# Attention with two passes of heads: probability buffers, the first-result load and the order of the second pass's products

**Profiler page.** One profiled execution on the slowest core, in us unless ns is written; L12 is line 12 of the kernel. 1 busy time (PEld: TensorE's weight loads), 2 busy tenths in 40 slices (PEclk: granted clock), 3 DMA queues, 4 the chain that ended last, 5 costly groups with the idle time before them and its releaser, 6 DMA issues.

```text
span 1616.9 us, 31138 instructions; the slowest of 8 cores (1559.2 to 1616.9 us)
## 1 busy us (share of the span) xinstructions
PE 1414.1 (87%) x8916; PEld 739.7 (46%) x8916; DVE 909.5 (56%) x1870; ACT 707.0 (44%) x1448; POOL 399.2 (25%) x797
## 2 busy tenths in 40 slices
PE   2678799999999899989999999956999899898984
PEld 1333344444444444445554555543555455555542
DVE  5563334456456541335566777742566777677753
ACT  3564312122121123335555555553566555656541
POOL 0011203222212212011114444451111243343321
PEclk8689899999999999989999999977999999999996
DMA  9989836899999669569999999987899999999862
GB/s 250 304 257 213 183 85 174 169 165 179 177 168 177 156 154 341 177 137 161 176 182 195 190 191 189 192 216 184 157 204 209 185 196 207 188 202 193 178 144 81
DMA packets 491132, 302.59 MB, mean 187 GB/s; under 512 B 420784, under 2 KB 431024, under 8 KB 488656
## 3 DMA queue, kind: packets, MB, share of 16 engines
q1 hardware_dynamic: 436912, 169.11, 57.6%
q0 software_dynamic: 41376, 106.23, 25.5%
q10 hardware_dynamic: 12672, 25.17, 5.4%
HBM read 155.34 MB, written 65.60 MB: 137 GB/s over the span
## 4 chain that ended last, share of the span: by engine, by line
PE 37%; SPq 21%; DMA 19%; issue 10%; DVE 8%; ACT 4%; DVEq 0%; POOL 0%; ACTq 0%; POOLq 0%
SPq L1918 20%; PE ps_all L555 14%; PE ps_all L821 10%; DMA work<-work 9%; DMA xu<-x_ext 3%; PE ps_all L748 3%; DMA xu<-wq 3%; DVE stat L925 2%; PE ps_all L712 2%; PE ps_all L659 2%; DMA kT_s<-work 2%; ACT work L1469 1%; PE ps_all L838 1%; PE ps_all L492 1%; PE ps_all L855 1%
## 5 line engine op out<-in xcount | busy, mean ns | idle before, releaser
L555 PE MATMUL ps_all<-w,work 128*128 128x512 bf16 x2304 | 525.0, 387 | 9.7 <-ACT work L1301 4.5
L1136 DVE TENSOR_REDUCE nm<-ps_all 128x1 f32<-128x1024 f32 (+7 forms) x288 | 292.8, 1017 | 156.1 <-PE ps_all L723 138.0
L555 PEld LDWEIGHTS ps_all<-w,work 128*128 128x128 bf16 x2304 | 227.2, 99 | 290.3 <-issue 34.3
L1469 ACT ACTIVATE work<-ps_all,nm 128x1024 bf16<-128x1024 f32 (+7 forms) x234 | 221.9, 948 | 223.7 <-DVE nm L1136 192.4
L821 PE MATMUL ps_all<-w,work 128*128 128x512 bf16 x1152 | 294.4, 388 | 24.4 <-DMA work<-oT_s 11.3
L659 PE MATMUL ps_all<-w,work 128*128 128x512 bf16 x1152 | 280.6, 389 | 3.4 <-DVE w L1116 3.4
L748 PE MATMUL ps_all<-w,work 128*128 128x128 bf16 x1856 | 137.7, 221 | 33.6 <-POOL work L1763 17.3
L821 PEld LDWEIGHTS ps_all<-w,work 128*128 128x128 bf16 x1152 | 106.4, 100 | 131.2 <-issue 38.5
L659 PEld LDWEIGHTS ps_all<-w,work 128*128 128x128 bf16 x1152 | 109.2, 100 | 121.5 <-issue 15.3
L925 DVE BATCH_NORM_STATS2 stat<-xu 128x6 f32<-128x512 f32 x192 | 128.6, 690 | 49.6 <-DMA xu<-x_ext 35.9
L748 PEld LDWEIGHTS ps_all<-w,work 128*128 128x128 bf16 x1856 | 120.2, 99 | 70.9 <-issue 39.2
(11 more groups left out here) (99 smaller groups left out, 1479.9 us busy)
## 6 DMA issues: line engine op xcount, KB each, us to landing
tab<-x_ext SPq DMA_DIRECT2D x72, 256.0 KB, 4.9
y<-work POOLq DMA_DIRECT2D x72, 256.0 KB, 4.8
xu<-x_ext SPq DMA_DIRECT2D x15, 1024.0 KB, 7.1
xu<-wq SPq DMA_DIRECT2D x13, 1024.0 KB, 8.2
w<-wk ACTq DMA_DIRECT2D x12, 1024.0 KB, 12.6
w<-wv ACTq DMA_DIRECT2D x12, 1024.0 KB, 8.0
unT_s<-work POOLq DMA_DIRECT2D x18, 512.0 KB, 6.5
kT_s<-work POOLq DMA_DIRECT2D x72, 128.0 KB, 2.6
```

The source lines that it names most:

```text
L555: i = e.matmul(K.bank(kv_bank(r)), K.unT[t % G][:, c * 128:(c + 1) * 128], K.w(w, qd, c), start=(c == 0), stop=(c == NCH - 1))
L1136: e.reduce_max(K.nm[:, n % 4:n % 4 + 1], reg[:, 0:128 * len(kv)], axis=AX, negate=True).then_inc(S.a_max, 1)
L1469: e.activation(p[:, 0:w], K.ps[:, (n % 2) * 1024:(n % 2) * 1024 + w], AF.Exp, bias=K.nm[:, n % 4:n % 4 + 1], accum_out=K.sums[:, n % 16:n ...
```

**Starting point.**

| | us |
|---|---|
| time, median of 3 runs | 1610.61 (1607.9 to 1618.12) |
| profiled execution's own time | 1618.46 |
| its span on the slowest core (core 4) | 1616.9 |
| spans of the even cores 0, 2, 4, 6 | 1604.1, 1585.0, 1616.9, 1599.8 |
| spans of the odd cores 1, 3, 5, 7 | 1572.6, 1569.7, 1567.6, 1559.2 |
| TensorE busy on core 4 | 1414.1 (87%) |
| VectorE, ScalarE, GpSimd busy | 909.5, 707.0, 399.2 |

**Reference program.**

```python
# x: (4, 4096, 2048) f32; wq, wk, wv, wo: (2048, 2048); 16 heads of 128
x = x + 0.5 * ffn(layernorm(x))
x = x + attn(layernorm(x))
x = x + 0.5 * ffn(layernorm(x))

def attn(h):
    q, k, v = split_heads(h @ wq), split_heads(h @ wk), split_heads(h @ wv)
    q, k = rotary(q), rotary(k)
    s = einsum('bhqd,bhkd->bhqk', q, k) * 128 ** -0.5
    s = where((k_pos > q_pos - 1024) & (k_pos <= q_pos), s, min)
    return merge(einsum('bhqk,bhkd->bhqd', softmax(s), v)) @ wo

def ffn(h):                       # 8 experts, rank 16, best 2
    w, sel = top_k(softmax(h @ gate_w.T), 2)
    combine = scatter(w / sum(w), sel)
    return einsum('ter,te,eor->to', einsum('td,erd->ter', h, lora_A), combine, lora_B) * 2
```

**Patch.** The 20 heads at the change of passes take their probability buffers from the same five in turn as the heads before them. The load of the first tile's `oT_s` and the last pieces of `wo` are issued earlier, and the store of the first pass's last result is issued later. In the second pass, the output products of steps 0 and 1 are split in another way around the norm transposes (`O_STEPS`), `pe_y_b` stands ahead of them, and so does the first `pe_av` of a tile step.

```diff
--- before.py
+++ after.py
@@ -421,7 +421,7 @@
     if n < tp[0]:
         return K.p[n % 5], K.t_p[n % 5], n // 5
     if n in tp:
-        return K.p[(n - tp[0]) % 3], None, None
+        return K.p[n % 5], None, None
     k = n - tp[-1] - 1
     return K.p[k % 3], K.t_r[k % 3], k // 3
 
@@ -432,10 +432,10 @@
     _, sem, k = p_slot(K, R, n)
     if n in tp:
         j = n - tp[0]
-        if j < 3:
-            e.wait_ge(K.t_p[j], 16 * count(tp[0], j, 5))
+        if j < 5:
+            e.wait_ge(K.t_p[n % 5], 16 * (n // 5))
         else:
-            p_transposed(e, K, R, j - 2)
+            p_transposed(e, K, R, j - 4)
     elif k >= 1:
         e.wait_ge(sem, 16 * k)
     elif n > tp[-1]:
@@ -877,6 +877,11 @@
     pe_y(e, K, s, 6 - s % 2)
 
 
+
+
+O_STEPS = ((0, 9, 14), (14, 14, 16), (0, 2, 9), (9, 11, 16), (0, 2, 9), (9, 11, 16))
+
+
 def pe_phase_b2(e, K, R):
     S = K.S
     for i in range(R.NQ + 4):
@@ -889,15 +894,17 @@
             if att:
                 pe_scores(e, K, R, a, h)
             pe_p(e, K, R, n - 2)
-            c0, c1, c2 = (9, 11, 16) if h % 2 else (0, 2, 9)
+            if y4 and h in (1, 3, 5) and i != R.NQ + 2:
+                pe_y_b(e, K, R, i - 4, h // 2 + 1)
+            if h == 1 and i <= R.NQ:
+                pe_av(e, K, R, a - 1, 2)
+            c0, c1, c2 = O_STEPS[min(h, 5)]
             if h < 6 and o2:
                 pe_o(e, K, R, i - 2, 1 + h // 2, c0, c1)
             if f3 and h < 2:
                 pe_x3(e, K, R, i - 3, h, n)
             if f3 and h == 2:
                 pe_gate_b(e, K, R, i - 3, n)
-            if y4 and h in (1, 3, 5) and i != R.NQ + 2:
-                pe_y_b(e, K, R, i - 4, h // 2 + 1)
             if h < 6 and o2:
                 pe_o(e, K, R, i - 2, 1 + h // 2, c1, c2)
             if h == 6 and o1:
@@ -913,8 +920,8 @@
             if h == 7 and i == R.NQ + 1:
                 for s in range(1, 4):
                     pe_y_b(e, K, R, R.NQ - 2, s)
-            if h in (1, 3) and i <= R.NQ:
-                pe_av(e, K, R, a - 1, h // 2 + 2)
+            if h == 3 and i <= R.NQ:
+                pe_av(e, K, R, a - 1, 3)
             if h in (5, 7) and att:
                 pe_av(e, K, R, a, h // 2 - 2)
 
@@ -1182,8 +1189,7 @@
         for sem in K.cast_q:
             e.wait_ge(sem, 8)
     if i == 1 and qd == 0:
-        for j in (3, 4):
-            e.wait_ge(K.t_p[j], 16 * count(tp_slots(R)[0], j, 5))
+        p_transposed(e, K, R, len(tp_slots(R)))
     if i >= 2:
         e.wait_ge(S.y_add, 4 * R.NT + g - 7)
     e.wait_ge(S.o_mm, g + 1)
@@ -1836,6 +1842,7 @@
                 pool_st_o(e, K, 2 * a - 3)
             if h == 1 and a == R.NQ - 1:
                 pool_qT(e, K, R, 0)
+                pool_oT(e, K, R, 0)
             if h == 2:
                 for m in plan[a]:
                     pool_k_load(e, K, R, m)
@@ -1883,7 +1890,7 @@
                 pool_mask(e, K, R, 8 * a + h - 2)
             if h == 0 and i == 0:
                 pool_st_o(e, K, 2 * R.NQ - 3)
-            if h == 0 and i == 1:
+            if h == 5 and i == 1:
                 pool_st_o(e, K, 2 * R.NQ - 1)
             if h == 1 and i + 1 < R.NQ:
                 pool_qT(e, K, R, i + 1)
@@ -1895,12 +1902,8 @@
                     pool_v_load(e, K, R, m)
             if h == 5 and i == 0:
                 pool_st_o(e, K, 2 * R.NQ - 2)
-            if i == 0 and h < 6:
+            if i == 0 and h < 7:
                 load_wo(e, K, R, 9 + h)
-            if i == 1 and h == 0:
-                load_wo(e, K, R, 15)
-            if h == 1 and i == 1:
-                pool_oT(e, K, R, 0)
             if h == 7 and 1 <= i < R.NQ:
                 pool_oT(e, K, R, i)
             if h % 2 == 0 and 0 <= i - 4 < R.NQ and i != R.NQ + 2:
```

**Estimate beforehand.** TensorE was taken to set the pace (94% busy from 1300 us on). Gains of 4.5 + 7 + 12 = 23.5 us, of which 22.5 were taken, gave 1588 us, range 1578 to 1600 us.

**Effect.** New time over old: 0.9945, so faster.

The changed kernel took 1609.91 us (median of 26 runs, 1594.91 to 1748.13); the kernel before, run beside it, took 1616.4 us (median of 26, 1603.22 to 1735.01). The ratio is 0.9945, with a 95% interval of 0.9919 to 0.9971: faster by 0.55%, about 8.9 us, where 22.5 us had been forecast. The medians hold executions in which one die ran at a lower clock; the ratio leaves them out.

What follows compares the result with a forecast made beforehand.

Steps and rivals of the forecast that it cites:

- seven ready products fill the wait, 0.8 us per tile step, 12 us in all: Second pass: products fill the norm transposes' 1.3 us wait, less a new half-microsecond copy-out wait; 12 us over 15 steps.
- Some 4 us of waiting to stay, so 7 us are gained: First output product: earlier oT_s load ends its 11.33 us wait; the second pass's own transposes keep some 4 us.
- I count 4.5 us, not 5.8: First exponential at the change of passes: five buffers in turn end TensorE's 5.83 us idle; last head's transpose limits gain.
- The strongest way to the other side: Own transposes no sooner than the oT_s load, copy-outs return the tile-step gain: only 4.5 us remain, some 1606 us.

**Why the prediction was right about the direction and wrong about the size.**

**The main cause of the outcome.** The kernel is 0.55% faster (interval 0.29% to 0.81%) mainly because the change of passes takes less time: 69.1 us and not 75.0 us there, averaged over the even cores, which own more tiles and end last. With that part of the change alone the ratio is 0.9956 (0.9914 to 0.9997). The new order of the second pass, alone, gives 1.0003 (0.9965 to 1.004). The two intervals overlap, so how the 0.55% is shared between the parts stays open. What is settled is that the order did not bring its forecast gain: it moves a wait and does not end it, and the forecast of 22.5 us leaned on it for more than half.

**The step that failed: "seven ready products fill the wait, 0.8 us per tile step, 12 us in all".** At full clock a full tile step takes 27.88 us before and 27.94 us after. The reading of the wait was right: the norm transposes stood 1.3 us for an exponential, and that wait is gone. But the transposes themselves start no sooner. Counted from the last product of the scores of step 0, on average over the undisturbed steps, they start at 2.55 us before and 2.78 us after, because it is an exponential on ScalarE that releases them, and it ends no sooner either (2.3 and 2.45 us). What follows them hangs on ScalarE as well. Its copy-out of 1.04 us must end before the next scores in that PSUM region, and the second half's transposes now stand behind 18 products with the values: they start at 6.4 us and not 5.6 us, and their copy-out ends at 8.2 us and not 7.4 us. So the scores of step 2 end only 0.2 us sooner (their last product at 8.78 for 8.97 us), and the gate products after them (the product of the transposed norm with the gate's weights), which wait for the exponential queued behind that copy-out, come at 9.55 us and not 9.46 us. There the gain is zero. TensorE's waits per full tile step were 1.42 us (the exponential) + 0.67 us (a sum on VectorE) and are 0.93 us (copy-outs) + 0.41 us (the sum) + 0.12 us (the gate) and less than 0.1 us each at several places. The forecast had seen a copy-out wait at one of the two halves and priced it at half a microsecond; it stands at both, and the gate behind them was not followed.

One run shows it: with ScalarE copying 128 columns and not 1024 the tile step of the changed kernel falls from 27.94 to 26.83 us. That is more than the 0.8 us the forecast had looked for, and it was ScalarE's to give. How much of it the old order would have had as well was not tried.

**Where the rest of the filled wait went.** TensorE's idle time per full tile step fell by about 0.3 us (from 2.25 to 1.90 us on average), while the step did not shorten. TensorE's busy time per step rose by about 0.4 us (medians of 25.79 and 26.18 us) with the same instructions. A product of 512 columns is shown as 0.38 us long, and in a stream the next begins 0.21 us after it; only the starts are observed, the ends are modelled in the profile. By these two figures a stop costs, as an estimate, some 0.17 us more than the idle time shown, and there are more stops: those over 0.15 us went from 2.2 to 3.8 per step. The Trainium skill says why, under "Step-by-step: what each phase is for" in "TensorE: Matmul & The Clock Gate": the drain of one product overlaps the fill of the next, and an isolated product can't hide its drain. The 0.21 us spacing of this trace agrees; the 0.38 us rests on the modelled end.

**What the order did give, which the forecast did not have.** In the kernel before, TensorE's clock fell to 1.2 GHz (granted clock 0.5) for 3.4 us at a time in 11 of 36 full tile steps (i8 to i16 on the four even cores), in all but two of them at step 0, where the long wait is, and such a step took 29.35 us where an undisturbed one took 27.88 us (medians). With the new order this happened in none of the 36, and the mean step fell from 28.45 to 28.07 us: 3.4 us over nine steps. After the last head, where no scores wait for the copy-outs, filling the wait shortened the end by 2.1 us (70.0 to 67.9 us). With the order alone the spans of the odd cores fell by 5.4 us on average and those of the even cores by 5.2 us. In the slowest core's time this could not be told from nothing; how much of it reaches the metric stays open.

**"Some 4 us of waiting to stay, so 7 us are gained" at the first output product.** The mechanism was right and the size was off. The wait for oT_s was 10.3 to 13.6 us on the even cores, 12.0 us on average. What ended last next was, as forecast, the transpose of the second pass's own first results; but 6.7 to 8.5 us stayed (7.8 us on average; on one core TensorE met it one step earlier, at a head whose probabilities it transposes itself, where ScalarE waited for such a DMA transpose), so 4.2 us were gained between these two executions. In the run with the new order alone, where this part was as before, the wait was 7.3 to 12.2 us (9.7 us on average), so the 4.2 us are uncertain by some 2 us. With three quarters of the last seven weight pieces left out, the transposes landed in 3.8 us and not 9.4 us, and at most 0.5 us of the wait was left. The weight loads, at 512 KB each from GpSimd's queue, keep the transposes of SyncE's queue waiting. The Trainium skill has this under "Issuing engines are not separate DMA queues" in "DMA: Bandwidth & Descriptors": DMAs of all issuing engines run on the same 16 DMA engines and interleave. The 3.8 and 9.4 us agree.

**"I count 4.5 us, not 5.8" for the first buffer.** The wait disappeared, as said. It had been read on one core, the worst but one: over the even cores it was 5.9, 1.5, 5.8 and 4.7 us. And, as forecast, part of it came back ahead of the products with the values of the last heads (2.65 us on core 0). TensorE's idle time over the whole change of passes fell by 7.1 us (31.7 to 24.5 us) and the stretch by 5.9 us, where the forecast had 11.5 us.

**The strongest way to the other side** (late own transposes, tile gain given back by the copy-outs, some 1606 us) was close to what happened: its second part in full, its first in part, for 7.8 of the 12.0 us stayed. A change of within 1% had been given a chance of 0.23, though the rows at hand, 1.04 us of copy-out ahead of either scores, spoke for its second part.

**What to carry to other kernels.**

When work is moved in front of a wait, ask whether the releaser comes sooner; if it doesn't, follow the releaser's own queue for a full period, for it sets when the next things may start, and work brought ahead of its input makes it later. Time the period at a fixed clock, before and after, and not the sum of the listed waits: short stops cost more than they show. When a load is taken off a wait, price the next one by what else is in the DMA queues at that moment, and read a wait on all cores that could end last before its length goes into a sum.

**What the runs showed of the hardware that was not expected.**

- A stall of 0.56 us and one of 1.64 us with two products between them, in a stretch that was otherwise over 90% busy, was followed on some tile steps by 3.4 us at half clock and on others by none; where the stall was filled there was no such stretch in the full steps of the even cores. On core 4 of the kernel before, the norm transposes after it took 1.01 us and not 0.61 us, and the seven products behind them 2.83 us and not 1.67 us:

```profile
1321.95 1.01 PE L838 MATMUL ps_all<-id_sb,work 128*128 128x128 bf16 x8 [1.64 <-ACT work L1469]
1322.76 2.83 PE L821 MATMUL ps_all<-w,work 128*128 128x512 bf16 x7
```

- Taking 2.7 MB (seven times 384 KB) of weight loads out of the change of passes shortened that stretch by 9.8 us (69.1 to 59.3 us), more than the 7.8 us wait that it was meant for. TensorE's idle time there fell by 8.6 us (24.5 to 15.9 us), and the time that it ran at half clock in the stretch fell from 33.3 to 22.2 us.
